# A decoder layer on eight cores: an early projection moved ahead of a transpose, the route gap from prepared weights, and half of the lag sums on VectorE

**Profiler page.** One profiled execution on the slowest core, in us unless ns is written; L12 is line 12 of the kernel. 1 busy time (PEld: TensorE's weight loads), 2 busy tenths in 40 slices (PEclk: granted clock), 3 DMA queues, 4 the chain that ended last, 5 costly groups with the idle time before them and its releaser, 6 DMA issues.

```text
span 79.4 us, 1452 instructions; the slowest of 8 cores (78.7 to 79.4 us)
## 1 busy us (share of the span) xinstructions
PE 73.2 (92%) x518; PEld 54.2 (68%) x518; DVE 52.7 (66%) x140; ACT 41.1 (52%) x107; POOL 31.1 (39%) x53
## 2 busy tenths in 40 slices
PE   4999959999999999889999999998999999999960
PEld 4999839478455466525563444687998989877850
DVE  0166799889999984999989956617275340446440
ACT  5024378274659989752678890433211123567610
POOL 3000111106738849999998986023000030031000
PEclk9999999999999999999999999999999999999999
DMA  0989999989868751000000000000000000000002
GB/s 18 270 106 269 294 286 294 311 241 240 241 201 239 164 214 46 0 0 0 0 0 0 0 0 0 12 0 0 0 0 0 0 0 0 8 0 0 0 0 66
DMA packets 3991, 6.99 MB, mean 88 GB/s; under 512 B 400, under 2 KB 2192, under 8 KB 3856
## 3 DMA queue, kind: packets, MB, share of 16 engines
q1 hardware_dynamic: 3840, 6.83, 31.3%
q10 hardware_dynamic: 144, 0.07, 0.3%
HBM read 6.77 MB, written 0.13 MB: 87 GB/s over the span
## 4 chain that ended last, share of the span: by engine, by line
PE 64%; DVE 12%; DMA 9%; ACT 6%; issue 2%; SPq 2%; DVEq 0%
PE PS L387 10%; DMA x_all<-in_x_past 9%; DVE xc L1039 5%; PE PS L571 5%; PE PS L363 5%; PE PS L577 4%; PE PS L478 4%; PE PS L373 4%; PE PS L595 3%; PE PS L629 2%; PE PS L494 2%; PE PS L551 2%; PE PS L335 2%; PE PS L446 2%; SPq L284 2%
## 5 line engine op out<-in xcount | busy, mean ns | idle before, releaser
L1039 DVE SCALAR_TENSOR_TENSOR xc<-PS,lead_sb,xc 128x446 f32<-128x446 f32 (+2 forms) x24 | 15.0, 672 | 1.5 <-ACT xc L655 1.4
L363 PE MATMUL PS<-ones 128*128 128x128 f32 x80 | 13.1, 318 | 1.1 <-DVE ones L975 1.1
L363 PEld LDWEIGHTS PS<-ones 128*128 128x128 f32 x80 | 12.3, 231 | 1.5 <-DVE ones L975 1.1
L387 PE MATMUL PS<-hT,w_x 128*128 128x448 f32 x24 | 10.3, 552 | 0.0
L713 ACT ACTIVATE xc<-xc 128x448 f32<-128x448 f32 x10 | 5.6, 572 | 3.4 <-DVE xc L1039 3.4
L926 POOL TENSOR_TENSOR src<-xsd,ex_slot 128x512 f32<-128x512 f32 x6 | 6.3, 1091 | 0.0
L494 PEld LDWEIGHTS PS<-ident_sb,xc 128*128 128x128 f32 (+1 forms) x32 | 3.6, 133 | 3.8 <-issue 2.0
L387 PEld LDWEIGHTS PS<-hT,w_x 128*128 128x128 f32 x24 | 4.1, 190 | 2.8 <-issue 2.6
L1076 DVE TENSOR_TENSOR past_src<-PS,w_past 128x512 f32<-128x512 f32 x8 | 5.4, 682 | 0.3 <-PE PS L494 0.3
L874 POOL COPY hT_own<-hT 128x64 f32<-128x64 f32 x4 | 1.0, 258 | 11.5 <-ACT hT L667 11.5
L655 ACT ACTIVATE xc<-PS,lead_sb 128x448 f32<-128x448 f32 x8 | 5.0, 625 | 1.0 <-PE PS L387 1.0
(11 more groups left out here) (189 smaller groups left out, 151.2 us busy)
## 6 DMA issues: line engine op xcount, KB each, us to landing
x_all<-in_x_past SPq DMA_DIRECT2D x4, 256.0 KB, 4.3
experts_w<-in_ctxT SPq DMA_DIRECT2D x1, 1024.0 KB, 15.9
w_z<-in_w_z SPq DMA_DIRECT2D x1, 512.0 KB, 10.9
w_out_sb<-in_w_out SPq DMA_DIRECT2D x1, 512.0 KB, 13.4
cb_m<-in_cb_masks SPq DMA_DIRECT2D x1, 448.0 KB, 9.7
w_x<-in_w SPq DMA_DIRECT2D x1, 384.0 KB, 6.4
lead_sb<-in_lead SPq DMA_DIRECT2D x1, 305.0 KB, 6.2
w_qk<-in_w_qk SPq DMA_DIRECT2D x1, 256.0 KB, 10.1
```

The source lines that it names most:

```text
L363: pe.matmul(PS[:, bank, 0:P], ones[:, :], ones[:, :], start=True, stop=True)
L387: mm = pe.matmul(unit_psum(n), w_tile(m, kd), hT[:, kd, 2 * pair:2 * pair + 2, 0:PAST], start=(kd == 0), stop=(kd == KD - 1))
L1039: dve.scalar_tensor_tensor(mine[:, :, tap:], unit_psum(n)[:, :, 0:PAST - tap], conv_w[:, m, HALO - tap:TAPS - tap], mine[:, :, tap:], ALU. ...
```

**Timings so far.**

- time before, median of 3: 81.22 us (81.22 to 81.44)
- profiled execution: its own time: 81.12 us
- span of its slowest core (core 2): 79.4 us
- spans of all cores: 78.7 to 79.4 us
- mean granted TensorE clock of the cores: 0.994 to 1.000
- TensorE busy: 73.2 us (92%)
- VectorE busy: 52.7 us (66%)
- ScalarE busy: 41.1 us (52%)
- GpSimd busy: 31.1 us (39%)
- chain that ended last, by engine: PE 64%, DVE 12%, DMA 9%, ACT 6%
- warming products (L363): 80 records, 13.1 us

**Reference program.**

```python
def _ssm(x, ...):                    # block 1, on layernorm(x)
    z, xBC, dt_raw = split(x @ W_in.T)
    xBC = silu(causal_conv(xBC, conv_w))          # 4 taps
    dt = softplus(dt_raw + dt_bias); a = -exp(A_log) * dt
    y = chunked_scan(...) + D * xs
    yz = y * silu(z)
    return (yz * rsqrt(mean(yz * yz) + EPS) * norm_w) @ W_out.T
...
def _L0_ffn_ref(x, ...):             # block 3, on layernorm(x)
    x = silu(x_prev * conv_w[:, 0] + x * conv_w[:, 1])
    q = silu(x @ Wq); k = x @ Wk; v = x @ Wv; g = x @ Wg
    q, k = rotary(q), rotary(k)
    logits = einsum('bhld,hdr->bhlr', v, router_w)       # two routes
    scores = softmax(logits); onehot = one_hot(argmax(scores))
    norm = 1 / cumsum(onehot over l)                     # where > 0
    q_exp = q * scores * onehot * norm; k_exp = k * onehot
    o = tril(q_exp @ k_exp.T * HDK ** -0.5) @ v
    o = (o - mean(o)) / sqrt(var(o) + EPS)               # per head of 16
    return (silu(g) * o) @ Wout
```

**Change tried.**

- In the first stretch, TensorE's list has the product of tile 0 with batch 1 ahead of the turn of batch 2, and ScalarE's list has its first tap ahead of the copy of the turned batch 2.
- The gap weights `w_gap = Wv @ route` are computed on the chip, from a new load of Wv by rows (256 KB), on TensorE behind the experts' last product, and copied to SBUF by ScalarE. Four of the nine warming products that stood there (WARM_SCALE) are taken out. The gap is then one more projection of `xc3`.
- The order of the projections is gap, k, q, v in place of v, k, gap, q; all four copies of the values now stand together behind q's silu.
- For the second half of the channels, VectorE adds lags 1, 2 and 3 to lag 0 in SBUF, and TensorE does one product in place of four. These adds stand ahead of the eps root in VectorE's list.

```diff
@@ -52,7 +52,7 @@
 
 
 WARM_LOAD = (6, 2, 2)
-WARM_START, WARM_GATE, WARM_NORM, WARM_TURN, WARM_SCALE, WARM_ROUTE, WARM_HEADS = 12, (2, 1), 2, 2, 9, 2, (2, 2)
+WARM_START, WARM_GATE, WARM_NORM, WARM_TURN, WARM_SCALE, WARM_ROUTE, WARM_HEADS = 12, (2, 1), 2, 2, 5, 2, (2, 2)
 
 
 PAIR_AT = [sum(B - d for d in range(lag)) for lag in range(B)]
@@ -121,6 +121,7 @@
         ident, decay_m, cb_m = sb("ident_sb", P), sb("decay_m", NDECAY, OWN), sb("cb_m", NS + 1, P)
         ids, experts_w = sb("ids_sb", P, dt=I32), sb("experts_w", E, KD, D)
         w_qk, w_v, w_g = sb("w_qk", KD, 2 * DK), sb("w_v", KD, DV), sb("w_g", KD, DV)
+        v_by_row, w_gap = sb("v_by_row", KD, D), sb("w_gap", KD, P)
         conv3_w, w_out3 = sb("conv3_w_sb", 2, D), sb("w_out3_sb", KD, D)
         heads_m, lag_rot, route_m = sb("heads_m", KD + 1, P), sb("lag_rot_sb", B - 1, P), sb("route_m", KD + 1, P)
 
@@ -212,6 +213,8 @@
         router_d_ready, route_ready, k_sb, turned_ps, ln3, rs3_ready, diag3_ready, tap3_ready, xc3_ps, xc3_ready = sems(
             "router_d_ready route_ready k_sb turned_ps ln3 rs3_ready diag3_ready tap3_ready xc3_ps xc3_ready")
         gap_ps, q_ps, k_ps, v_ps, g_ps = sems("gap_ps q_ps k_ps v_ps g_ps")
+        w_gap_ps, w_gap_ready = sem("w_gap_ps"), sem("w_gap_ready")
+        lag_sums = sem("lag_sums")
         gap_ready, cnt_ready, eps_root_ready, eps_ready = sems("gap_ready cnt_ready eps_root_ready eps_ready")
         q_sb, v_sb, g_sb, route, q_same, prod_ready, weights_ps, weighed, o_ps, sq3_ready, var_ps, \
             dev_ready, var_log, gated, og_ready, o3_ps, out_ready, stored = sems(
@@ -224,7 +227,7 @@
         SEAM_BANKS = (1, 2)
         TOK_BANKS = (4, 0)
         YZT_BANKS = (6, 0)
-        X1T_BANK, UP_BANKS, RS_BANK, Y2_BANK = 0, (1, 2), 4, 5
+        X1T_BANK, UP_BANKS, RS_BANK, Y2_BANK, W_GAP_BANK = 0, (1, 2), 4, 5, 3
         XC3_BANKS = (6, 4)
         GAP_BANK, Q_BANK, K_BANK, TURNED_BANK, V_BANK, G_BANK = 1, 2, 3, 4, 0, 5
         WEIGHT_BANKS, O_BANKS, VAR_BANKS, O3_BANKS = (6, 2), (3, 4), (1, 0), (5, 6)
@@ -304,6 +307,7 @@
             load(flat(experts_w[:, :, :, :], "p e k n"), t["ctxT"], in_experts)
             load(flat(w_qk[:, :, :], "p k n"), t["w_qk"], in_last)
             load(flat(w_v[:, :, :], "p k n"), t["w_v"], in_last)
+            load(flat(v_by_row[:, :, :], "p k n"), t["w_v_rows"], in_last)
             load(flat(w_g[:, :, :], "p k n"), t["w_g"], in_last)
             load(conv3_w[:, :, :], t["conv3_w"].partition_broadcast(P), in_last)
             load(flat(heads_m[:, :, :], "p s j"), t["heads"], in_heads)
@@ -422,9 +426,9 @@
             pe.wait_ge(hT_sb, 1)
             first_channels(0, 0)
             first_channels(1, 0)
-            transpose_h(2)
             pe.wait_ge(hT_sb, 2)
             first_channels(0, 1)
+            transpose_h(2)
             transpose_h(3)
             first_channels(1, 1)
             keep_warm(WARM_LOAD[2], FIRST_WARM_BANK)
@@ -579,6 +583,14 @@
             mm.then_inc(y2_ps, 1)
 
 
+            pe.wait_ge(in_last, 80)
+            pe.wait_ge(route_ready, 1)
+            pe.wait_ge(x1_mean_ready, 1)
+            for kd in range(KD):
+                for vd in range(KD):
+                    mm = pe.matmul(PS[:, W_GAP_BANK, kd * P:(kd + 1) * P], v_by_row[:, vd, kd * P:(kd + 1) * P], route_m[:, vd, :],
+                                   start=(vd == 0), stop=(vd == KD - 1))
+            mm.then_inc(w_gap_ps, 1)
             keep_warm(WARM_SCALE)
             pe.wait_ge(tap3_ready, 2)
             pe.wait_ge(diag3_ready, 1)
@@ -596,18 +608,13 @@
                 return mm
 
             keep_warm(WARM_ROUTE)
-            pe.wait_ge(in_last, 64)
+            pe.wait_ge(w_gap_ready, 1)
+            project3(PS[:, GAP_BANK, 0:P], lambda kd: w_gap[:, kd, :], first=True).then_inc(gap_ps, 1)
+            project3(PS[:, K_BANK, 0:P], lambda kd: w_qk[:, kd, DK:2 * DK]).then_inc(k_ps, 1)
+            project3(PS[:, Q_BANK, 0:P], lambda kd: w_qk[:, kd, 0:DK]).then_inc(q_ps, 1)
             for n in range(KD):
-                mm = project3(PS[:, V_BANK, n * P:(n + 1) * P], lambda kd: w_v[:, kd, n * P:(n + 1) * P], first=(n == 0))
+                mm = project3(PS[:, V_BANK, n * P:(n + 1) * P], lambda kd: w_v[:, kd, n * P:(n + 1) * P])
             mm.then_inc(v_ps, 1)
-            project3(PS[:, K_BANK, 0:P], lambda kd: w_qk[:, kd, DK:2 * DK]).then_inc(k_ps, 1)
-            pe.wait_ge(route_ready, 1)
-            pe.wait_ge(v_sb, 1)
-            for kd in range(KD):
-                mm = pe.matmul(PS[:, GAP_BANK, 0:P], route_m[:, kd, :], pairs(v[:, kd, :, :], 0).rearrange("p n t -> p (n t)"),
-                               start=(kd == 0), stop=(kd == KD - 1))
-            mm.then_inc(gap_ps, 1)
-            project3(PS[:, Q_BANK, 0:P], lambda kd: w_qk[:, kd, 0:DK]).then_inc(q_ps, 1)
             pe.wait_ge(in_heads, 48)
             pe.wait_ge(k_sb, 1)
             for lag in range(1, B):
@@ -623,19 +630,24 @@
             for vd in range(KD):
                 pe.matmul(PS[:, WEIGHT_BANKS[vd], 0:NPAIR * OWN], heads_m[:, vd, :],
                           prod[:, :, :].rearrange("p n t -> p (n t)"), start=True, stop=True).then_inc(weights_ps, 1)
-            for kd in range(KD):
-                pe.wait_ge(weighed, kd + 1)
-                for lag in range(B):
-                    mm = pe.matmul(PS[:, O_BANKS[kd], lag * OWN:P], route_m[:, KD, :],
-                                   pairs(pv[:, kd, :, :], lag).rearrange("p n t -> p (n t)"),
-                                   start=(lag == 0), stop=(lag == B - 1))
-                mm.then_inc(o_ps, 1)
-            pe.wait_ge(eps_ready, 1)
-            for kd in range(KD):
+            pe.wait_ge(weighed, 1)
+            for lag in range(B):
+                mm = pe.matmul(PS[:, O_BANKS[0], lag * OWN:P], route_m[:, KD, :],
+                               pairs(pv[:, 0, :, :], lag).rearrange("p n t -> p (n t)"), start=(lag == 0), stop=(lag == B - 1))
+            mm.then_inc(o_ps, 1)
+
+            def variance(kd):
                 pe.matmul(PS[:, VAR_BANKS[kd], 0:P], heads_m[:, kd, :], eps_own[:, :], start=True, stop=False)
                 pe.wait_ge(sq3_ready, kd + 1)
                 pe.matmul(PS[:, VAR_BANKS[kd], 0:P], heads_m[:, KD, :], o_sq[:, kd, :], start=False, stop=True)\
                   .then_inc(var_ps, 1)
+
+            pe.wait_ge(lag_sums, B - 1)
+            pe.matmul(PS[:, O_BANKS[1], 0:P], route_m[:, KD, :], pairs(pv[:, 1, :, :], 0).rearrange("p n t -> p (n t)"),
+                      start=True, stop=True).then_inc(o_ps, 1)
+            pe.wait_ge(eps_ready, 1)
+            for kd in range(KD):
+                variance(kd)
             keep_warm(WARM_HEADS[0])
             for kd in range(KD):
                 pe.wait_ge(og_ready, kd + 1)
@@ -683,8 +695,8 @@
             first_tap_of_first(0, 0)
             deviation(3)
             first_tap_of_first(1, 0)
+            first_tap_of_first(0, 1)
             turned(2)
-            first_tap_of_first(0, 1)
             turned(3)
             act.wait_ge(first_ps, 2 * FIRST)
             first_tap_of_first(1, 1)
@@ -815,6 +827,9 @@
 
             act.wait_ge(ln3, 1)
             act.activation(x2[:, :], PS[:, Y2_BANK, 0:D], ACT.Copy).then_inc(x2_ready, 1)
+            act.wait_ge(w_gap_ps, 1)
+            act.activation(w_gap[:, :, :], PS[:, W_GAP_BANK, 0:KD * P].rearrange("p (k j) -> p k j", k=KD), ACT.Copy)\
+               .then_inc(w_gap_ready, 1)
             act.wait_ge(rs3_ready, 1)
             act.activation(diag3[:, :], ident[:, :], ACT.Copy, scale=rs3[:, :]).then_inc(diag3_ready, 1)
             for n, kd in enumerate(reversed(range(KD))):
@@ -825,15 +840,14 @@
                                PS[:, V_BANK, 0:DV].rearrange("p (k t) -> p k t", k=KD)[:, :, 0:(B - lag) * OWN],
                                ACT.Copy).then_inc(v_sb, 1)
 
-            act.wait_ge(v_ps, 1)
-            lay_out_values(0)
             act.wait_ge(k_ps, 1)
             act.activation(k[:, :], PS[:, K_BANK, 0:P], ACT.Copy).then_inc(k_sb, 1)
             act.wait_ge(route, 1)
             act.activation(gap[:, :], PS[:, GAP_BANK, 0:P], ACT.Abs).then_inc(gap_ready, 1)
             act.wait_ge(q_ps, 1)
             act.activation(pairs(q, 0).rearrange("p n t -> p (n t)"), PS[:, Q_BANK, 0:P], ACT.Silu).then_inc(q_sb, 1)
-            for lag in range(1, B):
+            act.wait_ge(v_ps, 1)
+            for lag in range(B):
                 lay_out_values(lag)
             act.wait_ge(g_ps, 1)
             act.activation(g[:, :, :], PS[:, G_BANK, 0:DV].rearrange("p (k t) -> p k t", k=KD), ACT.Silu).then_inc(g_sb, 1)
@@ -1164,7 +1178,7 @@
             dve.bn_aggr(mv3[:, :], st3[:, :]).then_inc(ln3, 1)
             dve.wait_ge(ln3, 2)
             dve.tensor_scalar(ve3[:, :], mv3[:, 1:2], EPS, None, ALU.add).then_inc(ln3, 1)
-            dve.wait_ge(in_last, 64)
+            dve.wait_ge(in_last, 80)
             dve.wait_ge(x2_ready, 1)
```

(6 more changed lines are left out.)

**Predicted.** TensorE was taken to be on the chain that ends last in both stretches; 0.45 us early and 0.4 late, 0.85 from 81.22, gave 80.37. Predicted 80.4 us, range 79.95 to 80.95.

**Outcome.** The kernel now needs 1.0% less time.

The changed kernel takes 80.25 us (median of 4 runs, 80.21 to 80.87) against 81.22 us before: a ratio of 0.9896, 95% interval 0.9868 to 0.9925. In a second set of rounds it took 80.14 us against 80.81 us (0.9903, 0.9876 to 0.9929). The profiled execution was the slowest of its four, 80.87 us, with a span of 79.1 us on core 3. The others took 80.21 to 80.27.

The account below looks back on a forecast made before the run.

Parts of the forecast that it names:

- 0.45 us early: First stretch: batch 1's first product fills TensorE's idle time; step sizes and convolutions come 0.4 to 0.55 us earlier, counted 0.45.
- 0.4 us late: Last block: gap projected first from prepared weights, no copy of values needed; weights and then variances start 0.4 us earlier.
- Late, up to the weights: TensorE's 34 matmul records at 0.11 to 0.12 us set the weights' start: about 70.1 instead of 70.52, gaining 0.4.
- The lag sums: Second half's o: eight records become two, but VectorE's adds (0.65 to 0.75 us) keep eps root near 72.7; no further gain.
- a hole of 0.85 us: TensorE's idle time before batch 2's turn takes the 0.92 us product (0.76 steady); the turn starts some 0.05 us later.
- no load is in the way: Behind batch 2's turn no load holds the work, so VectorE's busy middle begins and ends 0.45 us earlier.
- VectorE's middle: Counter-case: VectorE's full middle absorbs the early gain; with delayed eps root and diagonal 81.5 us; slower overall given 0.05.
- The prepared weights cost nothing: Before the last block's projections: the gap's weights are prepared in a time that warming products filled.
- The other way out that was named: Late counter-case: adds and ScalarE's copy of prepared weights delay eps root and diagonal by 0.5 us; slower overall given 0.05.

Follow-up runs that it names:

- late part alone: The changed kernel with the first stretch's order put back to that of the kernel before: 80.34 us, ratio 0.9937 (0.9917 to 0.9958) to the kernel before.
- early part alone: The kernel before with only the first stretch's two list orders changed: 80.61 us, ratio 0.9957 (0.9931 to 0.9984) to the kernel before.

**Why the prediction was right in its sum, and wrong in how it divided it.**

The forecast was 80.4 us, from 0.45 us early (the product moved ahead of batch 2's turn) and 0.4 us late (the gap first, from prepared weights); 80.25 us was measured, against 81.22 before (ratio 0.9896, 0.9868 to 0.9925).

**The main cause.** The gap no longer waits for the values to be projected and copied. With prepared weights it is the first projection, so VectorE's chain from the sign test to the last product ends before TensorE has finished the other projections. The weights' products then follow g directly. From the first projection to the start of the last addition every core takes 9.78 to 9.80 us where it took 10.37 to 10.39, that is 0.59 us. The late part alone took 80.34 us against 80.92. Keeping TensorE fed isn't enough: with only the order changed (v, k, q, gap), it ran without a break through the projections, then waited 0.35 us for VectorE, whose sign test came no earlier, and the kernel took 80.85 us, no gain. In the full change the early sign test and TensorE's freedom from the copied values come together; a kernel with only the first, or with the prepared weights in another order of k, q and v, was not run.

**Late, up to the weights: right in kind, under-sized.** The prediction was that TensorE's own records would set the start of the weights, and it counted them at 0.11 to 0.12 us each for a gain of 0.4 us; 0.49 us came. The stretch is 3.80 us with TensorE busy all of it, 0.11 us for each of its 34 projection and turned records. A further 0.10 us stood in no term: before, VectorE's product came last and the first weight load and the matmul of the weights both began at 70.52; after, the product is there early, the load begins at 70.31 and the matmul at 70.42, so the load runs beside g's last matmuls, and weighing starts 0.81 us later instead of 0.91. The Trainium skill, in "TensorE: Matmul & The Clock Gate", section "LDWEIGHTS (loading the stationary operand)", puts such a load at columns over 1.2 in ns, an estimate of 107 ns for 128 columns. The trace agrees as to the distance from load to matmul, 0.11 us, while the record of one load is 0.19 us long.

**The lag sums: right that they bring nothing, with one time wrong.** The prediction was that the three adds on VectorE would leave the eps root at 72.7 "where it was", and that the variances would start 0.4 us earlier, as much as the weights and no more. Counted from the first projection the root came at 6.27 us (72.89 less 66.62) instead of 6.47 and the variances 0.61 us earlier, 6.95 instead of 7.56. What holds is the trade itself. The three adds measured 0.74 us (0.65 to 0.75 forecast). They move TensorE's last lag product forward and the eps back: with the adds undone the kernel took 80.03 us against 80.92 (0.9893), with the adds alone 80.94 against 80.81 (1.0012), and from first weighing to the start of the last addition all kernels take 5.17 to 5.20 us. Without them TensorE comes last to the variances, with them ScalarE's square of the eps root. With the adds the root waits for VectorE itself. With the adds undone it waited 0.55 us for the exponential of the gap, which stands behind a table load of 1.28 us that follows g's silu; "ScalarE: Activation LUTs" of the Trainium skill, section "What ACT_TABLE_LOAD costs", has about 1283 ns, and the trace agrees.

**Early: moving the product was right, the load was overlooked, and the size holds only for some cores.** The prediction moved a product of batch 1 into a hole of 0.85 us that TensorE had ahead of batch 2's turn. It took the hole of one core for every core, and said that no load is in the way. One was: VectorE normalises batch 2 only behind the statistics of batch 3, which waited 0.55 us for their load on that core. Where that load came late, the step sizes came 4.15 us behind batch 3's statistics instead of 4.63 (0.48 gained). Where it was in time they came 4.51 behind (0.12 gained), since the moved product then held the turn for 0.4 us, not 0.05. The early part alone took 80.61 us against 80.92, a gain of 0.31 us by the medians; its interval, 0.13 to 0.56, does not exclude the 0.45, but by the traces only the cores with a late load gained that much. That the gain isn't absorbed by VectorE's middle was right: 51.80 to 51.83 us from step sizes to block 3 in all kernels.

**The prepared weights cost nothing**, as forecast. ScalarE copies them at 64.06 to 64.45 and turns to the diagonal at 64.67, when GpSimd's reciprocal root is there; that is 1.95 us ahead of the first projection, against 1.96 before. The additional 256 KB load lands at about 26 us and is first read at 62.75. The other way out that was named, eps root and diagonal delayed by 0.5 us, did not come. The adds do hold the root back, but by 0.15 us: on one core of each kernel it begins 1.66 us behind the first weighing with them and 1.51 without.

So the two parts were mis-sized in opposite directions, 0.45 for 0.31 and 0.4 for 0.59. That the errors cancelled in the sum, 0.85 us where the parts measure 0.90 together, was luck. The whole change measured 0.97 us in one set of rounds and 0.67 in the other.

**What to carry to other kernels.**

When a decision (a sign, a mask) gates a chain on another engine, look at what it is computed from: if it is linear in an input that is there earlier, fold its weights once in a stretch where the engine only keeps warm, and issue it first. Feeding the engine by order alone gained nothing here, since another engine's chain started no sooner. Taking records from one engine to another pays only if the receiving engine isn't in a chain that ends at the same join: ask which of the two ends last before and after.

A product moved into a hole that a load makes is worth at most the hole of that core, and less where the load comes in time; read it on all cores, not on the one of the page. Ask also which load makes the hole. Here batch 2's own statistics were done, and its normalisation stood behind batch 3's in VectorE's list. Whether putting it ahead would gain was not run.

**What the runs showed that was not expected.**

- Batch 3's statistics began at times between 8.96 us (core 6) and 10.66 us (core 3) in one and the same execution of the changed kernel, although all cores issue the same loads. The longest of the four loads of `x_all` took 6.0 us from issue to landing on core 6 and 8.0 us on core 3. This fits the profiled execution's 80.87 us: core 3, where VectorE waited 1.59 us for batch 3, had the longest span. The other three executions took 80.21 to 80.27, and no trace of them is kept.
- The stages behind the step sizes repeat within 0.03 us, between cores and between kernels where the change leaves them alone, so stage lengths show parts of 0.1 us that the medians can't.
